# Self attention in a decoder layer: one matmul per block of scores, and V held in four column tiles

## The chip, the cores and the metric

The program runs on one core of a Trainium2 chip. Its engines work side by side and are tied together by semaphores: TensorE (PE in the profile, with PEld for the loading of its stationary operand), VectorE (DVE), ScalarE (ACT), GpSimd (POOL) and the queues that issue DMA (SP). The metric is the device time of one execution in microseconds (us), as the median of several runs.

## What is computed

A decoder layer on x of 8 sequences x 256 tokens x 256 channels: a state-space block, a cross attention, then `x + attention(rmsnorm(layernorm(x)))` and a mixture of experts. The change touches the self attention only:

```python
q = (x @ wq).reshape(B, S, 16, 16).transpose(0, 2, 1, 3)   # 16 heads of 16
k = (x @ wk).reshape(B, S, 4, 16).transpose(0, 2, 1, 3)    # 4 kv heads
v = (x @ wv).reshape(B, S, 4, 16).transpose(0, 2, 1, 3)
q, k = q * cos + _rotate_half(q) * sin, k * cos + _rotate_half(k) * sin
k, v = jnp.repeat(k, 4, axis=1), jnp.repeat(v, 4, axis=1)
scores = jnp.einsum('bhqd,bhkd->bhqk', q, k) / 4.0
scores = jnp.where(causal, scores, -jnp.inf)
attn = jax.nn.softmax(scores, axis=-1)
out = jnp.einsum('bhqk,bhkd->bhqd', attn, v)
return out.transpose(0, 2, 1, 3).reshape(B, S, D) @ wo
```

## The kernel before

The batch is worked off in four groups of two sequences (512 tokens, `GN`). Each group runs three stages one after the other, `stage_mamba`, `stage_cross` and `stage_attention`; a last stage does the experts for all groups. So everything said of `stage_attention` happens four times, and each stage is a block of its own in which every engine has one list of instructions that it works off in order.

Numbers are held as pairs: a value rounded to the format fp32r (`high`) and the rest (`low`), so that products of pairs come near fp32. A plain fp32 matmul appears in the profile as two records, a fp32r matmul or a transpose as one.

`stage_attention` has a head, a loop and a tail.

*Head.* TensorE projects q, k, v for four token tiles t. VectorE rotates q and k into `rot` (two buffers), ScalarE rounds them (`split`), GpSimd takes the rests (`ks`, `qs`), TensorE turns them (`turn_first`).

*Loop.* It has `NHD` = 32 head steps n: kv head m = n // 8, sequence b = n % 8 // 4, head of the group r = n % 4. Per step:

- `scores(n)` on TensorE: q of four heads lies in 128 rows (head, high or low, 16). A copy masked to head r (`qv`, made by GpSimd at L1270) is stationary, and two repeated forms of k (`kv`, parts 0 and 1) are moving, so two fp32r matmuls for each of two query tiles, four in all, 128 or 256 columns long (the causal half is left out).
- `masked(n)` on VectorE: two instructions that add the causal mask, scale and find the row maximum (L1595). ScalarE takes the exponentials (L1507, L1510).
- `turn(n)` on TensorE: three fp32 transposes of the probabilities into a bank (L1355); `place(n)` copies them to `pt`, on ScalarE for even n (L1518) and on VectorE for odd n (L1603). `pt` has four buffers.
- `values(n)` on TensorE: the turned probabilities are stationary, V of all four kv heads with a column of ones each is moving (68 columns), three fp32 matmuls (L1367). After each pair of steps VectorE's `normalise` inverts the sums (128x4) and multiplies (128x64) into `ot`.

TensorE's order in iteration n is `scores(n + 2)`, `turn(n)`, sometimes `build` (q or k of the next kv head), `values(n - 1)`. At n = 8 to 16 VectorE also does steps of the next group's layer norm (`next_norm`), at n = 22 and 26 TensorE turns its result (`NEXT`).

*Tail.* The normalised heads are turned by TensorE (`turn_half`), rounded by ScalarE and VectorE, multiplied with `wo` (`project(0)` to `project(3)`), added, squared, normalised (`norm`) and stored; matmuls of the next group's first stage are put in between.

Of the kernel before, what the change touches and what calls it, by code (L numbers as in the profile page):

```python
# [13 lines left out]
P = 128  # L14
# [3 lines left out]
GT = 4  # L18
# [20 lines left out]
AVW = AD + 1  # L39
# [21 lines left out]
def constants():  # L61
# [7 lines left out]
    c[:, C_ROW:C_ROW + REP] = (i[:, None] % (REP * AD)) // AD == np.arange(REP)[None, :]  # L69
# [158 lines left out]
def load_weights(nc, ctx, I, W, RAWS, K, XN, ps, stored):  # L228
# [7 lines left out]
    with ExitStack() as own:  # L236
# [7 lines left out]
        @block.sync  # L244
        def _(sp):
            sp.dma_start(XN[:], I["x"][0]).then_inc(s["x_in"], 16)
            sp.dma_start(raw[:, :, CONV], I["win"][:, :, CONV]).then_inc(s["win_conv_in"], 16)
            sp.dma_start(raw[:, :, GATE], I["win"][:, :, GATE]).then_inc(s["win_gate_in"], 16)
            sp.wait_ge(s["small_in"], 144)
            for n in LATE:  # L250
                sp.dma_start(RAWS[n][:], I[n]).then_inc(s[f"{n}_in"], 16)
            sp.wait_ge(s["x_in"], 16)
            sp.sem_inc(stored, 32)
# [515 lines left out]
def stage_cross(nc, ctx, g, W, RAWS, K, XN, XG, CX, KL, ps, s, w, last):  # L769
    with ExitStack() as own:  # L770
# [220 lines left out]
        def _(act):  # L991
# [50 lines left out]
            for n in range(2 * NU + 4):  # L1042
# [109 lines left out]
def stage_attention(nc, ctx, g, I, W, K, XN, XG, RAW, rows_of, ps, s, weights_in, last):  # L1152

    weights, at_rows, at_out = rows_of
    with ExitStack() as own:
# [19 lines left out]
        ra, rb = sb("ra", [P, 2, NR * AD]), sb("rb", [P, 2, NR * AD])  # L1175
        rot = sb("rot", [P, 2, NR * AD])
        ks = sb("ks", [P, GT, AKV, 2, AD], FR)
        v = sb("v", [P, GT, AKV, AVW])


        if g == NG - 1:
            qv = sb("qv", [P, 2, REP, GN], FR)
        kv = sb("kv", [P, 2, 2, GN], FR)
        qb = rot[:].rearrange("p a b -> p (a b)")[:, 0:GN]
        kT = sb("kT", [P, GN], FR)
        repeat = sb("repeat", [P, 2 * AKV, 2 * REP, AD], FR)
        NB = 3
        pp = sb("pp", [P, 4, NB * P])
        nm = sb("nm", [P, 4, QT])
        pt = sb("pt", [P, 4, NB * P])  # L1190
        rc = sb("rc", [P, 2, 2 * QT])
        ot = sb("ot", [P, GT, AH * AD])
# [13 lines left out]
        early = pt[:, 3, 0:QT * P]  # L1206

        def first_q(hf):

            return early if hf == 0 else qb[:, QT * P:GN]  # L1210
# [5 lines left out]
        def rows(r):  # L1216

            return K["const"][:, C_ROW + r:C_ROW + r + 1]
# [5 lines left out]
        def turned(bank):  # L1224
            return bank[:].rearrange("p (k n) -> p k n", k=KD)

# [22 lines left out]
        def _(pool):  # L1249
            pool.memset(v[:, :, :, AD], 1.0).then_inc(s["ones_set"], 1)  # L1250
            pool.tensor_copy(repeat[:], identr.bitcast(F32).rearrange("p (a d) -> p a d", d=AD).unsqueeze(2)
                             .to_broadcast([P, 2 * AKV, 2 * REP, AD])).then_inc(s["repeat_set"], 1)
            for t in range(GT):

                pool.wait_ge(s["qk_high"], 2 * t + 2)
                q = rot[:, t % 2, 0:AH * AD].rearrange("p (g d) -> p g d", g=AKV)
                k = rot[:, t % 2, AH * AD:NR * AD].rearrange("p (g d) -> p g d", g=AKV)
                pool.tensor_tensor(ks[:, t, :, 1, :], k, ks[:, t, :, 0, :].bitcast(F32), ALU.subtract).then_inc(s["qk_low"], 1)
                pool.tensor_tensor(qs[:, t, :, 1, :], q, qs[:, t, :, 0, :].bitcast(F32), ALU.subtract).then_inc(s["qk_low"], 1)
            for hf in range(2):  # L1260
                pool.wait_ge(s["first_q_placed"], hf + 1)
                for r in range(FIRST, REP):
                    pool.tensor_scalar(qv[:, 0, r, cols(hf)], first_q(hf), rows(r), None,
                                       ALU.mult).then_inc(s["q_masked"], 1)
            for m in range(1, AKV):
                pool.wait_ge(s["built_placed"], 3 * m - 2)
                if m >= 2:
                    pool.wait_ge(s["scores_ready"], PER * (m - 1))
                for r in range(REP):
                    pool.tensor_scalar(qv[:, m % 2, r, :], qb, rows(r), None,  # L1270
                                       ALU.mult).then_inc(s["q_masked"], 1)

        @block.tensor
        def _(pe):
# [11 lines left out]
            def turn_first(hf):  # L1286

                pe.wait_ge(s["qk_low"], 2 * QT * (hf + 1))
# [4 lines left out]
                for t in range(QT):  # L1293
                    ins = pe.transpose(QB[hf][:, t * P:(t + 1) * P].bitcast(FR),
                                       qs[:, hf * QT + t, 0].rearrange("p a b -> p (a b)"), identr)
                ins.then_inc(s["first_q_built"], 1)

            def repeat_first(hf):
# [4 lines left out]
                for part in range(2):  # L1303
                    ins = pe.matmul(VB[hf][:, part * QT * P:(part + 1) * QT * P],
                                    repeat[:, part].rearrange("p a d -> p (a d)"), kT[:, cols(hf)], start=True, stop=True)
                ins.then_inc(s["first_kv_built"], 1)

            def build(i):
# [4 lines left out]
                else:  # L1313
                    pe.wait_ge(s["first_q_placed"], 2)
                    pe.wait_ge(s["first_masked"], 2 * FIRST)
                if what:
                    pe.matmul(BB[:], repeat[:, 2 * m + what - 1].rearrange("p a d -> p (a d)"), kT[:], start=True,
                              stop=True).then_inc(s["built_ready"], 1)
                    return
                for t in range(GT):  # L1320
                    ins = pe.transpose(BB[:, t * P:(t + 1) * P].bitcast(FR), qs[:, t, m].rearrange("p a b -> p (a b)"), identr)
                ins.then_inc(s["built_ready"], 1)

            def scores(n):
                m, b, r = where(n)
                if m == 0:
                    if r < FIRST:
                        pe.wait_ge(s["first_masked"], FIRST * b + r + 1)
                    else:
                        pe.wait_ge(s["q_masked"], (REP - FIRST) * b + r + 1 - FIRST)  # L1330
                    if r == 0:
                        pe.wait_ge(s["first_kv_placed"], b + 1)
                else:
                    if n % PER == 0:
# [856 lines left out]
```

## Time and profile before

| | us |
|---|---|
| median of 3 runs (1341.07 to 1345.21) | 1342.6 |
| the profiled execution: its time | 1341.4 |
| the profiled execution: span from first to last instruction | 1339.6 |
| one self-attention stage of the four, from its first TensorE work to the end of its tail (935 to 1022) | 87 |
| of it the loop, from the first head's probabilities to the output projection | 51 |

The times are of executions; busy times and starts are of the profiled one. A line L1345 is line 1345 of the kernel above. Busy time of TensorE is a union of records that overlap, since matmuls are pipelined: what counts for a chain is the distance from one start to the next, and rows that carry start times are read that way. A bracket behind a row gives idle time ahead of it and what ended that.

### The profile page before, as it was taken

Reading aid. Unit: us, or ns where it says so; the run is one execution under the profiler, and the core shown is the slowest. Engines: PE = TensorE matmul, PEld = TensorE weight load, DVE = VectorE, ACT = ScalarE, POOL = GpSimd, SP = SyncE. Lnnn points to the kernel's source line nnn. Section 1 sums busy time; section 2 is a strip of 40 time slices with the busy share of each in tenths; the row PEclk is TensorE's granted clock in tenths of the full one; section 3 lists DMA queues with packets and bytes.
Section 4 is the critical chain, followed back from the end, with each engine's and each line's share of the span. In section 5 each row is a group of like instructions: output and inputs, shape, how many; then the busy total and the mean of one; then the engine's idle time right before and its main releaser. Section 6 shows DMA issues by size and latency. Waiting matters only on the chain. (4 is left out here: it accounts for less than half of the span.)

```text
span 1339.6 us, 24169 instructions
## 1 busy us (share of the span) xinstructions
PE 1189.9 (89%) x7674; PEld 1005.6 (75%) x7674; DVE 893.1 (67%) x2863; ACT 688.7 (51%) x1759; POOL 439.6 (33%) x469
## 2 busy tenths in 40 slices
PE   5888988989899899889989989898995589999997
PEld 4676778957677797677778867677894568888886
DVE  6766757767575677666767766585687875555553
ACT  4638816653585475537717663684575123323322
POOL 2306515140243431314415140242430283333332
PEclk9988999989999999999999989899997599999999
DMA  6016500010561001026400010651701012222221
GB/s 259 1 41 150 126 17 1 1 63 1 120 153 43 17 2 64 1 59 149 109 17 1 1 63 1 144 139 49 284 2 35 12 21 40 33 40 41 33 40 24
DMA packets 45657, 80.30 MB, mean 60 GB/s; under 512 B 8448, under 2 KB 18176, under 8 KB 45024
## 3 DMA queue, kind: packets, MB, share of 16 engines
q1 hardware_dynamic: 37376, 69.19, 19.1%
q0 software_dynamic: 6720, 9.18, 4.3%
q8 instruction: 66, 1.08, 0.4%
q10 hardware_dynamic: 1440, 0.39, 0.2%
q14 instruction: 55, 0.45, 0.1%
HBM read 28.01 MB, written 8.78 MB: 27 GB/s over the span
## 5 line engine op out<-in xcount | busy, mean ns | idle before, releaser
L864 POOL TENSOR_TENSOR b_pp<-b_pp,b_rc 128x512 f32<-128x512 f32 x128 | 133.0, 1042 | 249.6 <-DVE b_rc L1085 249.5
L1046 ACT ACTIVATE b_pp<-b_pp,b_nm 128x256 f32<-128x256 f32 x256 | 127.9, 501 | 38.2 <-DVE b_nm L1079 37.3
L1079 DVE CUSTOM_DVE_ANT_0 b_pp<-bank,mask 128x256 f32<-128x256 f32 x256 | 97.8, 421 | 60.5 <-PE bank L910 59.7
L1367 PE MATMUL bank<-c_v,c_pt 128*128 128x68 f32 x768 | 102.1, 269 | 4.4 <-DVE c_pt L1603 4.0
L1791 POOL DMA_INDIRECT out<-e_ys,e_ids x35 | 56.4, 1612 | 144.9 <-DVE e_ys L2034 144.7
L1367 PEld LDWEIGHTS bank<-c_v,c_pt 128*128 128x128 f32 x768 | 97.3, 191 | 8.1 <-DVE c_pt L1603 7.2
L1905 ACT ACTIVATE e_th<-bank 128x512 f32<-128x512 f32 x35 | 21.0, 601 | 153.7 <-PE bank L101 153.7
L99 PE MATMUL bank<-e_up_low,e_xh 128*128 x210 | 90.1, 429 | 7.6 <-DVE e_xl L207 6.0
L1270 POOL TENSOR_SCALAR c_qv<-c_rot,const 128x512 fp32r<-128x512 f32 x48 | 74.3, 1568 | 64.4 <-ACT c_rot L1483 64.4
L1345 PE MATMUL bank<-c_kv,c_qv 128*128 128x128 f32 (+1 forms) x512 | 89.1, 298 | 0.0
L1595 DVE CUSTOM_DVE_ANT_0 c_pp<-bank,const 128x128 f32<-128x128 f32 (+1 forms) x256 | 79.9, 349 | 11.2 <-PE bank L1345 10.8
L908 PE MATMUL bank<-k_low_twice,b_qst 128*128 128x256 f32 x256 | 73.9, 312 | 15.0 <-DMA b_qst<-b_ql 13.4
L101 PE MATMUL bank<-e_up_high,e_xh 128*128 x210 | 84.3, 401 | 0.0
L100 PE MATMUL bank<-e_up_high,e_xl 128*128 x210 | 83.8, 399 | 0.0
L922 PE MATMUL bank<-const,b_pp 128*128 128x128 f32 x512 | 78.2, 276 | 2.7 <-POOL b_pp L864 2.7
L196 PE MATMUL bank<-identr 128*128 128x512 f32 x184 | 54.2, 445 | 28.9 <-PEq L770 16.1
L2017 DVE SCALAR_TENSOR_TENSOR e_th<-e_th,bank 128x512 f32<-128x512 f32 x70 | 38.7, 554 | 59.5 <-ACT e_th L1905 52.4
L908 PEld LDWEIGHTS bank<-k_low_twice,b_qst 128*128 128x128 f32 x256 | 49.6, 194 | 37.1 <-DMA b_qst<-b_ql 16.0
L1507 ACT ACTIVATE c_pp<-c_pp,c_nm 128x128 f32<-128x128 f32 x128 | 51.4, 402 | 48.9 <-DVE c_nm L1595 48.3
L934 PE MATMUL bank<-b_pt,b_va 128*64 128x256 f32 x512 | 69.4, 392 | 1.5 <-issue 1.5
L1355 PE MATMUL bank<-const,c_pp 128*128 128x128 f32 x384 | 63.3, 274 | 5.4 <-ACT c_pp L1510 5.4
L196 PEld LDWEIGHTS bank<-identr 128*128 128x128 f32 x184 | 38.2, 216 | 39.0 <-issue 16.8
(410 smaller groups left out, 3646.0 us busy)
## 6 DMA issues: line engine op xcount, KB each, us to landing
b_kst<-b_kh SPq DMA_DIRECT2D x128, 128.0 KB, 2.3
k_low_twice<-b_kl SPq DMA_DIRECT2D x128, 128.0 KB, 2.4
b_qst<-b_ql SPq DMA_DIRECT2D x64, 128.0 KB, 2.3
raw_up<-in_w SPq DMA_DIRECT2D x4, 768.0 KB, 10.1
raw_down<-in_w SPq DMA_DIRECT2D x4, 768.0 KB, 11.8
XN<-in_x SPq DMA_DIRECT2D x5, 512.0 KB, 3.3
context<-in_ctxT SPq DMA_DIRECT2D x4, 512.0 KB, 5.9
mask<-in_mask SPq DMA_DIRECT2D x4, 512.0 KB, 6.3
```

Of the source, the lines that this page charges most:

```text
L99: pe.matmul(out, ah, bl, start=start, stop=False)
L100: pe.matmul(out, al, bh, start=False, stop=False)
L101: return pe.matmul(out, ah, bh, start=False, stop=stop)
L196: pe.matmul(bank[:].rearrange("p (a b) -> p a b", b=P), K["identr"][:], K["identr"][:].unsqueeze(1).to_broadcast([P, GN // P, P]), start=T ...
L864: pool.tensor_tensor(pp[:, n % PB], pp[:, n % PB], rc[:, n % PB].unsqueeze(2).to_broadcast([P, QT, S]), ALU.mult).then_inc(s["probs_normal ...
L908: pe.matmul(out, qst[:, j % 2, hp, tokens(b, qt)], klst[j % 2][:, hp, b * S:(b + 1) * S], start=True, stop=False)
L922: ins = pe.transpose(T2[n % 2][:, kt * S + qt * P:kt * S + (qt + 1) * P], pp[:, n % PB, qt, kt * P:(kt + 1) * P], ident)
L1046: act.activation(pp[:, n % PB, qt, :], pp[:, n % PB, qt, :], ACT.Exp, bias=nm[:, n % PB, qt:qt + 1], scale=-1.0, accum_out=sums[:, n % PB, ...
L1079: dve.tensor_tensor_reduce(out=pp[:, n % PB, qt, :], in0=S2[n % 2][:, qt * S:(qt + 1) * S], in1=mask[:, b * QT + qt, :], scale=-1.0, scala ...
L1345: ins = pe.matmul(SB[n % 3][:, qt * P:qt * P + w], qv[:, m % 2, r, at:at + P], kv[:, m % 2, part, b * S:b * S + w], start=part == 0, stop= ...
L1367: ins = pe.matmul(OB[u % 2][:, at:at + AKV * AVW], pt[:, n % 4, i * P:(i + 1) * P], v[:, b * QT + kt].rearrange("p a b -> p (a b)"), start ...
L1595: dve.tensor_tensor_reduce(out=pp[:, n % 4, w], in0=SB[n % 3][:, w], in1=causal[:, (QT - 1 - qt) * P:QT * P], scale=-AD ** -0.5, scalar=3e ...
```

## The change

- **Scores.** k is masked instead of q. Each head now has 64 rows: q high, q low, q high, q low against k high, k high, k low, k low, so that all four products come from one matmul. Two heads share 128 rows; `kv` holds two copies of k, each with the other head's rows zeroed (ScalarE does that with a scale per row while it copies). `scores(n)` has two matmuls instead of four, and GpSimd's masking of q is gone.
- **Head.** For this, q is written doubled: ScalarE's `split` writes two pieces of 256 columns per token tile instead of one, and GpSimd subtracts two instead of one.
- **Values.** `values(u)` runs once for four heads, behind step n = 4u + 5. V (32 columns: 16 of V, 16 zeros, or the other way round) is stationary, the turned probabilities of head r are moving, and head r writes to partitions 32r to 32r + 31: four column tiles of 128 x 32. Ones in place of V give the sums in the same layout. That is 16 fp32 matmuls per four heads, 8 of them 256 and 8 of them 128 columns long. `pt` has eight buffers.
- **Heads.** They come out turned, two kv heads m in one bank of 128 partitions x 256 tokens, with the sums in the bank's other half. `scale_heads` on VectorE inverts 128x256 sums and multiplies 128x256, four times per stage: at its iterations n = 16, 20 and 32, and once behind the loop. ScalarE rounds the result, GpSimd takes the rest. `turn_half` on heads, their roundings in the tail and `normalise` are gone; the rows of `wo` are loaded in another order by eight smaller DMAs.
- **Copies.** `place(n)` is on ScalarE for even n and for n = 6 to 14, on VectorE otherwise.
- `project_conv(0)` and `project_dt` of the next group change places in the tail.

```diff
-                    for part in range(2):
-                        ins = pe.matmul(SB[n % 3][:, qt * P:qt * P + w], qv[:, m % 2, r, at:at + P],
-                                        kv[:, m % 2, part, b * S:b * S + w], start=part == 0, stop=part == 1)
+                    ins = pe.matmul(SB[n % 3][:, qt * P:qt * P + w], qv[:, m % 2, r // 2, at:at + P],
+                                    kv[:, m % 2, r % 2, b * S:b * S + w], start=True, stop=True)
...
-            def values(n):
-                u, hp = n // 2, n % 2
-                b = where(n)[1]
...
-                for qt, i, kt in ((0, 0, 0), (1, 1, 0), (1, 2, 1)):
-                    at = (hp * QT + qt) * AKV * AVW
-                    ins = pe.matmul(OB[u % 2][:, at:at + AKV * AVW], pt[:, n % 4, i * P:(i + 1) * P],
-                                    v[:, b * QT + kt].rearrange("p a b -> p (a b)"), start=kt == 0, stop=kt == qt)
+            def values(u):
+                m, b, _ = where(REP * u)
+                for r in range(REP):
+                    pe.wait_ge(*placed(REP * u + r))
+                if u in (4, 5):
+                    pe.wait_ge(s["heads_scaled"], u - 3)
+                out = [OB[b][r * 2 * AD:(r + 1) * 2 * AD] for r in range(REP)]
+                one = ones[:, m % 2].rearrange("p a d -> p (a d)")
+                first, last = m % 2 == 0, m % 2 == 1
+                for r in range(REP):
+                    pe.matmul(out[r][:, 0:S], v[:, b * QT, m, :], pt[:, (REP * u + r) % VB_, 0:2 * P], start=first, stop=False)
+                for r in range(REP):
+                    pe.matmul(out[r][:, S:2 * S], one, pt[:, (REP * u + r) % VB_, 0:2 * P], start=False, stop=False)
+                for r in range(REP):
+                    pe.matmul(out[r][:, P:S], v[:, b * QT + 1, m, :], pt[:, (REP * u + r) % VB_, 2 * P:NB * P], start=False, stop=False)
+                for r in range(REP):
+                    ins = pe.matmul(out[r][:, S + P:2 * S], one, pt[:, (REP * u + r) % VB_, 2 * P:NB * P], start=False, stop=last)
                 ins.then_inc(s["values_ready"], 1)
...
+            for n in range(NHD + 2):
+                if n + AHEAD < NHD:
+                    scores(n + AHEAD)
                 if n < NHD:
                     turn(n)
...
-                if n >= 1:
-                    values(n - 1)
+                if n >= 5 and (n - 5) % REP == 0:
+                    values((n - 5) // REP)
...
+            def scale_heads(e):
+                dve.wait_ge(s["values_ready"], (3, 4, 7, 8)[e])
+                if e >= 2:
+                    dve.wait_ge(s["heads_low"], e - 1)
+                ch.link(dve.reciprocal(inv[:], OB[e % 2][:, S:2 * S]))
+                dve.tensor_tensor(prod[:, e % 2], OB[e % 2][:, 0:S], inv[:], ALU.mult).then_inc(s["heads_scaled"], 1)
```

TensorE in the loop, before (scores, the three transposes, a build of k and the values of one head):

```order
L1345 MATMUL bank<-c_kv,c_qv 128x128 x2
L1345 MATMUL bank<-c_kv,c_qv 128x256 x2
L1355 MATMUL bank<-const,c_pp 128x128 x3
L1317 MATMUL bank<-c_kT,c_repeat 128x512
L1367 MATMUL bank<-c_v,c_pt 128x68 x3
```

TensorE after, at step n = 5: the values of four heads stand in one piece between the turn of head 5 and the scores of head 8.

```order
L1356 MATMUL bank<-c_kv,c_qv 128x128
L1356 MATMUL bank<-c_kv,c_qv 128x256
L1365 MATMUL bank<-const,c_pp 128x128 x3
L1378 MATMUL bank<-c_pt,c_v 32x256 x4
L1380 MATMUL bank<-c_pt,c_ones 32x256 x4
L1382 MATMUL bank<-c_pt,c_v 32x128 x4
L1384 MATMUL bank<-c_pt,c_ones 32x128 x4
```

So TensorE goes on to the next scores only behind 16 matmuls.

VectorE before, at n = 15 and 16 (ISA rows are the two masking instructions and the reading of their maxima, c_xr is the layer norm's last step, c_rc the inverted sums):

```order
L1632 TENSOR_SCALAR c_xr<-XN,c_mvn,c_rstn 128x256 x2
L1611 RECIPROCAL c_rc<-bank 128x4
L1612 TENSOR_TENSOR c_ot<-bank,c_rc 128x2x2x16
L1595 ISA c_pp,c_nm<-bank,const 128x128
L1595 ISA c_nm 128x1
L1595 ISA c_pp,c_nm<-bank,const 128x256
```

VectorE after, at n = 16 and 17: `scale_heads(0)` stands ahead of the masking of head 17.

```order
L1635 TENSOR_SCALAR c_xr<-XN,c_mvn,c_rstn 128x256 x2
L1617 RECIPROCAL c_inv<-bank 128x256
L1618 TENSOR_TENSOR c_prod<-bank,c_inv 128x256
L1602 ISA c_pp,c_nm<-bank,const 128x128
L1602 ISA c_nm 128x1
L1602 ISA c_pp,c_nm<-bank,const 128x256
L1602 ISA c_nm 128x1
L1610 COPY c_pt<-bank 128x384
```

So one wide inversion has taken the place of narrow ones, and the masking is queued behind it.

VectorE at the end of the loop after the change (c_pt is `place(29)`, then `place(31)`, c_ln the first addition of the tail):

```order
L1610 COPY c_pt<-bank 128x384
L1617 RECIPROCAL c_inv<-bank 128x256
L1618 TENSOR_TENSOR c_prod<-bank,c_inv 128x256
L1610 COPY c_pt<-bank 128x384
L1617 RECIPROCAL c_inv<-bank 128x256
L1618 TENSOR_TENSOR c_prod<-bank,c_inv 128x256
L1657 TENSOR_TENSOR c_ln<-c_ln,bank 128x256 x2
```

So `scale_heads(2)` stands ahead of the last copy, and `scale_heads(3)` ahead of the first addition.

## Rows read from the trace of the kernel before

**Rows 1.** The page: span, and busy time of each engine.

```profile
span 1339.6 us, 24169 instructions
PE 1189.9 (89%) x7674; PEld 1005.6 (75%) x7674; DVE 893.1 (67%) x2863; ACT 688.7 (51%) x1759; POOL 439.6 (33%) x469
```

**Rows 2.** Busy time by stretch: stretch, length, then PE, PEld, DVE, ACT, POOL, PEclk.

```profile
210.60:261.90 51.30, 49.98 (x435) 48.94 (x435) 37.87 (x188) 37.72 (x91) 18.79 (x13) 1.00 0.01 2
...
957.70:1008.90 51.20, 49.83 (x434) 48.78 (x434) 37.97 (x188) 37.73 (x91) 18.80 (x13) 1.00 0.12 46
```

**Rows 3.** Chain that ended last, one head step: start us, us, what.

```profile
988.45 0.51 PE bank L1345 x4
988.95 0.33 PE bank L1355 x3
989.28 0.62 PE bank L1367 x6
```

**Rows 4.** Timeline, fourth stage's loop ends: start us, us, engine, line.

```profile
957.24 0.51 ACT L1510 ACTIVATE c_pp<-c_pp,c_nm 128x256 f32<-128x256 f32 x1
...
1006.13 0.51 ACT L1510 ACTIVATE c_pp<-c_pp,c_nm 128x256 f32<-128x256 f32 x1
...
1008.94 0.37 PE L99 MATMUL bank<-awo_low,c_parts 128*128 128x256 f32 x1
```

**Rows 5.** Timeline of TensorE in cross attention: transposes, column tiles of 64, scores.

```profile
882.78 0.60 PE L922 MATMUL bank<-const,b_pp 128*128 128x128 f32 x4
883.31 0.44 PE L934 MATMUL bank<-b_pt,b_va 128*64 128x256 f32 x2
...
884.01 0.39 PE L934 MATMUL bank<-b_pt,b_va 128*64 128x256 f32 x2
884.32 0.39 PE L908 MATMUL bank<-k_low_twice,b_qst 128*128 128x256 f32 x1
```

**Rows 6.** Timeline of VectorE, then ScalarE, one head step of the loop.

```profile
965.90 0.55 DVE L1603 COPY c_pt<-bank 128x384 f32<-128x384 f32 x1
966.37 0.28 DVE L1595 CUSTOM_DVE_ANT_0 c_pp<-bank,const 128x128 f32<-128x128 f32 x1
...
966.58 0.42 DVE L1595 CUSTOM_DVE_ANT_0 c_pp<-bank,const 128x256 f32<-128x256 f32 x1
...
966.69 0.40 ACT L1507 ACTIVATE c_pp<-c_pp,c_nm 128x128 f32<-128x128 f32 x1 [0.17 <-DVE c_nm L1595]
967.04 0.51 ACT L1510 ACTIVATE c_pp<-c_pp,c_nm 128x256 f32<-128x256 f32 x1
967.45 0.47 ACT L1518 ACTIVATE c_pt<-bank 128x384 f32<-128x384 f32 x1
```

**Rows 7.** VectorE by tile or line: inversions with ns min/median/max; an addition's mean.

```profile
L1948 DVE RECIPROCAL e_sm<-e_sm x1: 252/252/252, 1029.4 to 1029.4; 128x16 f32<-128x16 f32 x1
...
L670 DVE RECIPROCAL a_den<-a_den x4: 352/353/353, 27.1 to 779.6; 128x32 f32<-128x32 f32 x4
...
L1656 DVE TENSOR_TENSOR c_ln<-c_ln,bank 128x256 f32<-128x256 f32 x4 | 1.7, 417 | 0.6 <-PE bank L101 0.6
```

**Rows 8.** Timeline of the head: GpSimd's rests, and VectorE's rotation beside them.

```profile
947.19 0.32 POOL L1258 TENSOR_TENSOR c_ks<-c_rot,c_ks 128x64 fp32r<-128x64 f32 x1 [10.92 <-ACT c_parts L1459]
947.47 0.74 POOL L1259 TENSOR_TENSOR c_parts<-c_rot,c_parts 128x256 fp32r<-128x256 f32 x1
...
947.54 1.02 DVE L1584 TENSOR_TENSOR c_rot<-c_ra,c_rb 128x320 f32<-128x320 f32 x1
```

**Rows 9.** Timeline of the tail: the third output projection, and the norm's first instruction.

```profile
1012.46 0.39 PE L99 MATMUL bank<-awo_low,c_parts 128*128 128x256 f32 x1 [1.41 <-DVE c_parts L207]
...
1012.33 0.16 DVE L133 TENSOR_SCALAR c_nt<-c_ss 128x2 f32<-128x2 f32 x1
```

**Rows 10.** TensorE after a long idle: a timeline row, and its clock by stretch.

```profile
107.33 0.58 PE L908 MATMUL bank<-k_low_twice,b_qst 128*128 128x256 f32 x1 [3.19 <-DMA b_qst<-b_ql]
...
105.90:112.70 6.80, 5.37 (x19) 4.79 (x20) 2.24 (x7) 3.41 (x10) 3.72 (x3) 0.50 0.80 184
```

More of the change, by code:

```diff
@@ L38 @@
 AQKV = (AH + 2 * AKV) * AD
-AVW = AD + 1
 RMS_EPS = 1.1920928955078125e-07
@@ L1225, in turned, with by_scalar, placed @@
             return bank[:].rearrange("p (k n) -> p k n", k=KD)
+        def by_scalar(n):
+            return n % 2 == 0 or 6 <= n <= 14
+        def placed(n):
+            mine = [i for i in range(n + 1) if by_scalar(i) == by_scalar(n)]
+            return s["probs_placed_by_scalar" if by_scalar(n) else "probs_placed_by_vector"], len(mine)
         def where(n):
@@ L1260, in _ @@
[L1260 to L1271, printed above, removed]
+                for x in range(2):
+                    pool.wait_ge(s["qk_high"], 3 * t + 2 + x)
+                    pool.tensor_tensor(doubled(x, t)[:, :, :, :, 1, :], rotated(x, t), doubled(x, t)[:, :, :, :, 0, :].bitcast(F32),
+                                       ALU.subtract).then_inc(s["qk_low"], 1)
@@ L1273, in _ @@
+            for e in range(4):
+                pool.wait_ge(s["heads_high"], e + 1)
+                pool.tensor_tensor(heads[:, e // 2, 1, e % 2 * S:(e % 2 + 1) * S], prod[:, e % 2],
+                                   heads[:, e // 2, 0, e % 2 * S:(e % 2 + 1) * S].bitcast(F32), ALU.subtract).then_inc(s["heads_low"], 1)
         @block.tensor
@@ L1302, in repeat_first @@
                     pe.wait_ge(s["first_kv_placed"], hf)
-                for part in range(2):
-                    ins = pe.matmul(VB[hf][:, part * QT * P:(part + 1) * QT * P],
-                                    repeat[:, part].rearrange("p a d -> p (a d)"), kT[:, cols(hf)], start=True, stop=True)
+                ins = pe.matmul(VB[hf][:, 0:QT * P], repeated[:, 0], kT[:, cols(hf)], start=True, stop=True)
                 ins.then_inc(s["first_kv_built"], 1)
@@ L1314, in build @@
                     pe.wait_ge(s["first_q_placed"], 2)
[L1315 to L1318, printed above, removed]
+                if what == 2:
+                    pe.matmul(BB[:], repeated[:, m], kT[:], start=True, stop=True).then_inc(s["built_ready"], 1)
                     return
                 for t in range(GT):
-                    ins = pe.transpose(BB[:, t * P:(t + 1) * P].bitcast(FR), qs[:, t, m].rearrange("p a b -> p (a b)"), identr)
+                    ins = pe.transpose(BB[:, t * P:(t + 1) * P].bitcast(FR), pair(t, m, what), identr)
                 ins.then_inc(s["built_ready"], 1)
@@ L1633, in next_norm @@
                                           ALU.subtract, ALU.mult).then_inc(s["next_normed"], 1)
-            for n in range(NHD + 3):
+            for n in range(NHD + AHEAD + 1):
                 if n < NHD:
```

255 lines of the change are left out of this document (117 added, 138 removed).

## The prediction, made before the changed kernel ran

> **What bounds the kernel now.** I read the page's busy times first, then busy time by stretch, then the chain of waits inside the loop, and at last the timelines. TensorE is busy for 89% of the span [rows 1], but a change in one stage is priced in that stage. In the loop of a self-attention stage TensorE is busy for 49.8 to 50.0 of 51.3 us, at full clock; VectorE and ScalarE for 38 each, GpSimd for 19 [rows 2] (first and last of the four loops). The chain agrees: in a steady step it never leaves TensorE, and a step is 0.51 (scores) + 0.33 (turn) + 0.62 (values) = 1.46 us [rows 3]. So less TensorE work can shorten the loop, until another engine, or the order in which they wait for each other, sets its pace. From the end of head 0's exponentials (957.24 + 0.51 = 957.75) to the first output projection (1008.94) the loop takes 51.2 us [rows 4]. My sum is made on this stretch, four times, against the profiled execution's 1341.4; its span is 1339.6, the rest lies around it. The median of the runs is 1.2 above it and gets the same difference.
>
> **Engine loads after the change.** TensorE per four heads: scores 4 x 0.25 (half of 0.51), turns 4 x 0.33, and values. Their price is bounded by the nearest rows, the two column tiles of the cross attention [rows 5]: four fp32 matmuls of 256 columns, eight records. The first two start at 883.31, the last two at 884.01, so records come in pairs and three pairs take 0.70; with 0.05 for the first load a pair takes 0.215. Two tiles thus run abreast. If four do, `values` costs 4 x 0.215 for its 256-column passes and 4 x 0.107 for the 128-column ones, 1.29 in all. Around it stands a change of layout: four transposes at 0.11 before the first pair (882.78 to 883.31 = 0.53) leave 0.09, and 884.01 + 0.215 to 884.32 leaves 0.10. So 1.29 + 0.05 + 0.19 = 1.53 per four heads, 0.38 per head against 0.62. If the tiles took turns in pairs, the matmuls would cost 2.58, and one after the other 5.2. I take 1.29, since rows 5 show a whole pair at once, and keep the ends for the rivals.
>
> That makes TensorE's load 3.85 per four heads, with builds 4.2, against 5.8. ScalarE's is 4 x (0.29 + 0.41) + 2 x 0.37 = 3.5 (starts in rows 6; neighbours overlap by 0.1), and with builds 4.5. VectorE's is 4 x (0.21 + 0.35) + 2 x 0.47 = 3.2 [rows 6]. By loads alone a step would fall to about 1.1.
>
> **The chain through the block of values** is longer than any load. Take 0 as the end of the exponentials of head n = 4u + 5. The turn starts at 0.05 and is issued by 0.44; values from 0.53; 1.29 + 0.05 + 0.10 later, at 1.97, TensorE is free for `scores(n + 3)`, because the order put it behind the block; VectorE has them 0.43 later (0.25, and 0.18 until the last column is out, an estimate from rows 3), at 2.40. ScalarE starts on a mask 0.32 after VectorE did (966.37 to 966.69) and its second part 0.35 after the first; that ends 0.51 later, at 3.58 [rows 6]. It then copies head n + 1 (held 0.37, to 3.85) and does head n + 4: 0.29 + 0.51, ending at 4.65. Then the next block begins. ScalarE waits for about 1 us of that, TensorE for 0.7. So 4.65 per four heads, 1.16 per head, where it was 1.46 plus builds.
>
> **The wide inversion.** Before, VectorE inverted 128x4. The trace has inversions of 16 columns at 252 ns and of 32 at 352 [rows 7], 6.25 ns more per column. Extended to 256 columns that is 0.352 + 224 x 0.00625 = 1.75 us. From below, a 128x256 addition from a bank takes 0.42 [rows 7]; an inversion so cheap would contradict the slope. I take 1.75 and add the multiplication: `scale_heads` holds VectorE for 2.2. At n = 16 it stands ahead of the masking of head 17, and at n = 20 ahead of head 21, each time the last head before a block of values. Counted as above: 2.40, masking of head 20 until 2.95, scaling until 5.15, then 0.32 + 0.35 + 0.51: 6.3 instead of 4.65. At n = 16 two steps of the layer norm (0.65) come on top: 7.0. At n = 32 it can start only when the block of step 29 is done (2.05), ends at 4.25, and `place(31)` (0.55) and the last block wait behind it: the first projection starts 4.25 + 0.55 + 0.05 + 1.44 = 6.3 after head 29.
>
> The Trainium skill (VectorE: DVE Perf Modes, "First, the fixed hardware budget") says that this inversion runs as an iterative divide with a repeat count of 8; at its 0.96 GHz that would be an estimate of 2.1 us for 256 columns. By that each of the four scalings of a stage costs 0.4 more, and the forecast would be 6 us later. The measured slope is 6 of those cycles per column, and the measurement decides here.
>
> **The sum for the loop.** Head 0 to 5, where ScalarE's load with two copies and two builds decides: 5 x 0.70 + 2 x 0.37 + 2 x 0.49 = 5.2. Three periods without scaling: 4.7 + 5.0 (copies and a double build of k fill ScalarE's wait) + 4.65. Heads 9 to 13, with the first root step of the norm on VectorE and a build: 5.4. Two with scaling: 7.0 + 6.3. End: 6.3. Together 44.6, against 51.2: 6.6 less. That GpSimd no longer masks q costs nothing and gains nothing by itself; it only takes a neighbour away from VectorE.
>
> **Head.** Per token tile ScalarE writes 256 columns more (0.3) and GpSimd subtracts 256 more (0.7). GpSimd's pieces now fill 1.7 of a cadence of 2.0, and VectorE's rotation, which took 1.02 beside GpSimd [rows 8], will meet it more often: GpSimd ends about 0.75 later. Behind it three fewer ScalarE passes stand ahead of the first exponentials, worth 0.7. I take 0, between -0.5 and +1.5 (if GpSimd always goes first).
>
> **Tail.** Gone are the turn of the heads and two passes of 0.6 and 0.7. Added behind the last block are the scaling 2.2, ScalarE's rounding 0.4, GpSimd's rest 0.74 [rows 8] and three hand-overs: the third projection starts 3.6 after the first. Before it was 1012.46 - 1008.94 = 3.5 [rows 9]. The norm's chain began at 3.4 [rows 9]; its additions now stand behind the scaling, at 2.3, and need 0.7 and a square of 0.6: 3.65. So +0.25. The eight smaller DMAs of `wo` and the cleared V lie beside work of the first stages and of the projections; I put them at nothing. Should the store's queue be late, a microsecond once.
>
> Per stage 6.6 - 0.25 = 6.35 less, times four 25.4: 1341.4 - 25.4 = 1316, and **1317 us** for the median.
>
> **Rivals.**
>
> *Column tiles don't run four abreast: slower.* A tile's second pass can't start before its first has ended, and if TensorE kept strictly to the written order, the next tile's first pass would wait for that second one to start. Then each fp32 matmul costs one pass, 8 x 0.215 + 8 x 0.107 = 2.58 instead of 1.29. The block stands on the chain in all eight periods: +10.3 per stage, +41 in all, 1358 us. It decides from 2.1 us per block on (25.4 / 32 = 0.79 more), where the gain is gone. Against it: rows 5, where the same order with two tiles gave pairs from the first record on. For it: no row shows more than two tiles. The Trainium skill (TensorE: Matmul & The Clock Gate, "Part 3: Packing small matmuls") says that packed matmuls of different tiles run together but start and end in program order; by that rule this rival would hold. The trace of the cross attention speaks against it: its last pair started 0.70 after the first record, where the rule would make that about 0.9.
>
> *The clock falls.* TensorE now idles for about 2 us ahead of the blocks behind a scaling. After an idle of 3.19 us it ran at the lower of its two levels, 1.2 GHz [rows 10]; after one of 1.41 [rows 9] it did not. If it fell at both places, I reckon 2 us lost each time (TensorE's work on the chain of a period, 2.2 us, runs twice as long): 8 x 2 = 16, 1333 us.
>
> *The inversion is as cheap as an addition.* 1.35 less three times in the loop and about once in the tail: 5.4 per stage, 1295 us.
>
> *The saving doesn't reach the loop*, because head or builds take more than I reckon, up to 1.5 per stage: 1323, which is inside the forecast's own range.
>
> **How the numbers follow.** The forecast, 1305 to 1328 by plus or minus 0.3 us per period: 0.64. Column tiles taking turns, 1330 to 1358 and slower in most of it: 0.12. The clock: 0.10. The cheap inversion: 0.08. Something else, both ways: 0.06. The range 1296 to 1337 holds the forecast, the clock, and most of the cheap inversion. About 0.3%, 4 us, is what a measurement of this kernel can tell from no change: faster 0.87, within 0.04, slower 0.09, of which nearly all is the first rival.
>
> **What would show it.** Right: in the loop's timeline the four tiles of a group start within some 10 to 30 ns, and the block takes 1.3 to 1.5 us from first start to next scores; inversions of 128x256 near 1.75; exponential ends 4.6 to 4.7 apart per four heads in plain periods, 6.3 to 7.0 in the two with a scaling; loop 44 to 45. Wrong: a block of 2.6; a clock under 1.00 in the loop's stretch; VectorE or ScalarE without idle time there, which would mean that a load, not the chain, sets the pace; GpSimd's last rest in the head more than 1.5 us late.

## The result and the profile after

The changed kernel takes **1331.3 us** (median of 4 runs, 1328.2 to 1331.6) beside 1343.6 for the kernel before (4 runs): a ratio of **0.9907 [0.9888, 0.9925]**, 12.3 us faster. The forecast was 1317, 25 to 26 us faster. The direction holds, and the time lies in the stated range of 1296 to 1337, but above the forecast's own 1305 to 1328; the gain is just under half of what was forecast. The profiled execution took 1328.2 us.

The page, span and busy times, as in [rows 1]:

```profile
span 1326.4 us, 24036 instructions
PE 1145.7 (86%) x7686; PEld 930.1 (70%) x7686; DVE 886.0 (67%) x2743; ACT 696.0 (52%) x1803; POOL 376.5 (28%) x453
```

The four loops, from the end of head 0's exponentials to the first output projection, as in [rows 2] (stretch, length, then PE, PEld, DVE, ACT, POOL, PEclk, DMA share, GB/s):

```profile
210.38:258.19 47.81, 40.05 (x446) 31.28 (x446) 35.86 (x161) 39.19 (x99) 2.19 (x3) 0.93 0.01 2
456.15:503.72 47.57, 39.92 (x445) 31.24 (x445) 35.74 (x161) 39.19 (x100) 2.20 (x3) 0.93 0.01 2
702.24:748.78 46.54, 37.73 (x445) 28.90 (x446) 35.58 (x161) 38.79 (x100) 2.19 (x3) 0.99 0.01 2
947.66:995.24 47.58, 39.90 (x445) 31.21 (x445) 35.75 (x161) 39.19 (x99) 2.21 (x3) 0.93 0.13 49
```

TensorE lost 10 to 12 us of work per loop and GpSimd 16.6, as meant, but the loop fell only from a mean of 51.3 to one of 47.4, where 44.6 was forecast. Two things are new: the granted clock, 1.00 before [rows 2], is 0.93 in three loops; and ScalarE now works 39.2 of 47.6 us. The fourth loop again, cut where the exponentials of heads 0, 5, 9, 13, 17, 21, 25 and 29 end:

```profile
947.66:953.59 5.93, 5.88 (x31) 5.55 (x32) 2.97 (x16) 5.57 (x15) 0.00 (x0) 0.58 0.99 379
953.59:958.73 5.14, 4.51 (x60) 3.63 (x59) 3.93 (x22) 4.90 (x13) 0.00 (x0) 1.00 0.02 6
958.73:964.41 5.68, 4.75 (x58) 3.60 (x57) 4.45 (x28) 5.46 (x15) 0.00 (x0) 1.00 0.00 0
964.41:971.87 7.46, 5.36 (x62) 4.06 (x60) 6.97 (x28) 5.59 (x16) 0.00 (x0) 1.00 0.01 2
971.87:978.24 6.37, 4.94 (x57) 3.77 (x57) 5.33 (x21) 5.14 (x15) 0.74 (x1) 1.00 0.00 1
978.24:983.33 5.09, 4.80 (x56) 3.66 (x56) 3.34 (x19) 5.09 (x15) 0.74 (x1) 1.00 0.02 5
983.33:988.09 4.76, 4.56 (x57) 3.63 (x56) 4.09 (x22) 4.22 (x13) 0.00 (x0) 1.00 0.00 0
988.09:995.24 7.15, 5.09 (x75) 3.29 (x74) 4.67 (x13) 3.21 (x8) 0.74 (x1) 0.89 0.01 2
```

Read the lengths against the forecast's periods (5.2, 4.7, 5.4, 7.0, 6.3, 5.0, 4.65, 6.3): the first and the last row are far off and are the two with a clock under 1.00; the three at 5.14, 5.68 and 7.46 are 0.3 to 0.5 long. In the second, third and sixth row ScalarE is busy for 95 to 100% of the time; the forecast's plain period had it waiting for about 1 us.

The four stages, from their first norm to their last, gained 13.3 us together (324.3 to 311.0) and the span 13.2: in this pair of executions nothing was won or lost elsewhere, and the eight DMAs of `wo` show no cost. The time outside the stages isn't that steady between kernels: 1015.3 before, 1015.4 here, but 1014.8 (e4) to 1021.3 (e2) in the experiments below, which change nothing there. So what an edit in the stage is worth is read from the stages first.

One block of values, timeline of TensorE:

```profile
972.41 0.64 PE L1378 MATMUL bank<-c_pt,c_v 128*32 128x256 f32 x8
972.86 0.61 PE L1380 MATMUL bank<-c_pt,c_ones 128*32 128x256 f32 x8
...
973.84 0.50 PE L1356 MATMUL bank<-c_kv,c_qv 128*128 128x128 f32 x2
```

Four tiles at once: eight records of 256 columns take 0.45 from first start to the next line's first start, and the next scores start 1.43 after the first start of the block. The single records of a pass start 7 ns apart (972.406, .413, .420, .426), its second pass at 972.646.

Head and end of the fourth stage, timeline of TensorE, with VectorE at the end:

```profile
944.83 0.36 PE L1313 MATMUL bank<-identr,c_ks 128*128 128x128 f32 x2 [1.48 <-POOL c_parts L1289]
...
947.71 0.90 PE L1365 MATMUL bank<-const,c_pp 128*128 128x128 f32 x3 [0.76 <-ACT c_pp L1523]
...
990.24 1.75 DVE L1617 RECIPROCAL c_inv<-bank 128x256 f32<-128x256 f32 x1
...
992.36 0.55 DVE L1610 COPY c_pt<-bank 128x384 f32<-128x384 f32 x1
...
993.05 0.64 PE L1378 MATMUL bank<-c_pt,c_v 128*32 128x256 f32 x8 [2.06 <-DVE c_pt L1610]
993.48 0.98 PE L1380 MATMUL bank<-c_pt,c_ones 128*32 128x256 f32 x8
...
995.24 0.58 PE L98 MATMUL bank<-awo_low,c_heads 128*128 128x256 f32 x1
...
998.88 0.39 PE L98 MATMUL bank<-awo_low,c_heads 128*128 128x256 f32 x1 [1.15 <-POOL c_heads L1293]
999.08 0.17 DVE L132 TENSOR_SCALAR c_nt<-c_ss 128x2 f32<-128x2 f32 x1 [0.84 <-ACT c_sq L1541]
```

In the head TensorE idles 1.48 us behind GpSimd's rests, has little to do, idles 0.76 and starts the loop at the lower level, 1.2 GHz: a turn takes 0.90, not 0.5. The third stage has the same wait of 1.48, starts its loop at full clock and reaches head 5 in 5.17. At the end of the fourth stage TensorE idles 2.06 us for VectorE's copy of head 31, which stands behind the third scaling; the block then drops to the lower level half-way through (0.64 for its first eight records, 0.98 for the next).

### The profile page after: what moved, and what is told of

Same layout as the page of the kernel before. It is cut to its first block and busy times, and to the rows that moved or that the text cites. A ratio compares the mean times of both kernels' runs of the same rounds, so it can differ in the third digit from the quotient of the medians.

```text
span 1326.4 us, 24036 instructions
## 1 busy us (share of the span) xinstructions
PE 1145.7 (86%) x7686; PEld 930.1 (70%) x7686; DVE 886.0 (67%) x2743; ACT 696.0 (52%) x1803; POOL 376.5 (28%) x453
## 5 line engine op out<-in xcount | busy, mean ns | idle before, releaser
L1365 PE MATMUL bank<-const,c_pp 128*128 128x128 f32 x384 | 68.6, 292 | 18.7 <-ACT c_pp L1523 11.8
L1293 POOL TENSOR_TENSOR c_heads<-c_prod,c_heads 128x256 fp32r<-128x256 f32 x16 | 11.7, 733 | 203.7 <-ACT c_heads L1505 203.7
L915 PE MATMUL bank<-b_kst,b_qst 128*128 128x256 f32 x256 | 67.5, 286 | 0.0
L651 DVE SCALAR_TENSOR_TENSOR a_cv<-bank,taps,a_cv 128x510 f32<-128x510 f32 (+2 forms) x72 | 53.5, 746 | 20.7 <-ACT a_cv L582 19.0
L195 PEld LDWEIGHTS bank<-identr 128*128 128x128 f32 x184 | 38.4, 217 | 39.2 <-issue 16.8
L1523 ACT ACTIVATE c_pp<-c_pp,c_nm 128x256 f32<-128x256 f32 x128 | 64.9, 507 | 0.0
L1365 PEld LDWEIGHTS bank<-const,c_pp 128*128 128x128 f32 x384 | 44.8, 147 | 28.2 <-ACT c_pp L1523 22.0
```

What stands on the lines that cost most here:

```text
L195: pe.matmul(bank[:].rearrange("p (a b) -> p a b", b=P), K["identr"][:], K["identr"][:].unsqueeze(1).to_broadcast([P, GN // P, P]), start=T ...
L1365: ins = pe.transpose(TB[n % 2][:, i * P:(i + 1) * P], pp[:, n % PB, i * P:(i + 1) * P], ident)
```

## Experiments

All start from the changed kernel (1331.3 us, ratio 0.9907). Ratios are to the kernel before on the same chip. Periods are from one stage at full clock unless said otherwise.

**e1, the last copy.**

```diff
-            return n % 2 == 0 or 6 <= n <= 14
+            return n % 2 == 0 or 6 <= n <= 14 or n == NHD - 1
...
+                if e == 3:
+                    dve.wait_ge(s["heads_scaled"], e)
```

> The copy of the last head (31) moves from VectorE, where it stands behind the third scaling, to ScalarE, which has nothing else to do there; the fourth scaling gets a wait for the third. Theory: the last period is long because the last block of values waits for VectorE (in the changed kernel it starts 2.33 us after TensorE's last turn, and runs its second half at half clock). Then the last block starts some 1.4 us earlier and entirely at full clock, the first projection follows GpSimd's rest of the third scaling and comes 1.5 us earlier, the third projection and the norm 2.1 us earlier: about -2.1 per stage, 1323 us, first projection 3.5 to 3.7 us after the end of head 31's exponentials (4.85 in the changed kernel's fourth stage). Rival 1: the rounding and the rest behind the scalings (ScalarE, GpSimd) set the end whatever the block does; then the third projection stays where it was and the time is 1331. Rival 2: only the clock is lost there: -0.6 per stage, 1329.

1326.1 us, 0.9883 [0.9866, 0.9899]. The end of its fourth stage, and the last period (from head 29) of its second:

```profile
990.83 0.64 PE L1378 MATMUL bank<-c_pt,c_v 128*32 128x256 f32 x8 [0.67 <-ACT c_pt L1500]
...
993.00 0.36 PE L98 MATMUL bank<-awo_low,c_heads 128*128 128x256 f32 x1 [0.66 <-POOL c_heads L1293]
...
995.91 0.19 PEld L98 LDWEIGHTS bank<-awo_low,c_heads 128*128 128x128 f32 x1 [1.51 <-POOL c_heads L1293]
...
495.59:501.34 5.75, 4.42 (x75) 2.89 (x75) 4.82 (x13) 3.60 (x10) 0.72 (x1) 1.00 0.01 3
```

The last period is 5.75 in all four stages, at full clock, and the third projection comes 2.91 after the first (3.64 before this edit). That is the theory, in place and size: 2.1 in the fourth stage, 0.76 of it clock. The four stages gained 8.0 us together (311.0 to 303.0), the kernel only 5, and the profiled span 2.2. The rest went outside them: that part takes 1021.2 in the profiled execution, 1015.4 in the changed kernel's. Between the second and the third stage, for one, it takes 170.8 at a mean clock of 0.94, where the changed kernel takes 168.1 at 0.96. So the lower clock is part of it; no run takes it apart.

**e2, the scalings three heads later.**

```diff
-        EVENTS, BUILDS = (2 * REP + 5, 3 * REP + 5, 6 * REP + 5), (0, 2, 3)
+        EVENTS, BUILDS = (2 * REP + 8, 3 * REP + 8, 6 * REP + 5), (0, 2, 3)
```

> The first and second scaling (inversion of 128x256 and multiplication, 2.2 us of VectorE) move three heads later, from ahead of the masking of the last head before a block of values to the place behind the masking of the two heads that VectorE does during a block. Theory: the chain of waits through the block sets the pace, VectorE idles 1.1 us behind those maskings, and the scalings cost so much only by their place; then the two periods that now take 7.45 and 6.38 fall to 5.6 to 6.2 and 5.0 to 5.8: together -2 to -3 per stage, -8 to -11 in all, 1320 to 1323 us. Rival: VectorE's load sets the pace, each scaling costs the same wherever it stands: 1331 us, with the same 13.8 us moved to other heads.

1331.7 us, 0.9921 [0.9904, 0.9937]: no gain. Heads 13 to 25 of its fourth stage:

```profile
969.19:974.61 5.42, 4.79 (x59) 3.70 (x58) 4.98 (x28) 5.42 (x15) 0.00 (x0) 1.00 0.02 3
974.61:981.41 6.80, 4.96 (x62) 3.96 (x61) 5.34 (x21) 5.11 (x14) 0.61 (x1) 1.00 0.01 1
981.41:988.17 6.76, 6.47 (x60) 4.47 (x58) 5.95 (x23) 5.12 (x14) 0.74 (x2) 0.75 0.02 4
```

Their sum is 18.98, in the changed kernel 18.92, close to the rival's forecast: the scalings cost about as much in the new place. The rival's reason doesn't hold as it stands, since VectorE idles 1.5 us in the second row. ScalarE waits 1.6 to 1.7 us in a period with a scaling and not at all in the one without; where it is busy throughout, it has no room to make up for what it waited. The last row has a clock of 0.75, and 0.75 to 0.76 in the other three stages. Its block takes 2.68 from first start to next scores, not 1.43, and the masking behind the scaling waits for these scores:

```profile
985.61 0.29 DVE L1602 CUSTOM_DVE_ANT_0 c_pp<-bank,const 128x128 f32<-128x128 f32 x1 [0.43 <-PE bank L1356]
```

This wait is 0.43 here and 0.13 to 0.53 in the other stages. So the clock costs something in that row, not settled exactly, but it hides no gain of 2 to 3 us.

**e3, TensorE kept busy in the head.**

```diff
-            keep_busy(pe, BB, K, 6)
+            keep_busy(pe, BB, K, 13)
```

> Seven more dummy matmuls of 512 columns fill the 1.7 us in which TensorE waits for GpSimd's rests in the head of each stage; nothing of the result changes. Theory: the lower clock at the start of three of the four loops (5.93 us from the exponentials of head 0 to those of head 5, against 5.17 in the one stage that had full clock there) comes from that wait; then all four stages read 5.1 to 5.3 and the time falls by 2 to 3 us, to 1328.5. Rival: the clock falls for the wait behind it (0.75 us until the first turn) or for the small work between: it stays at 0.50 there and the time at 1331.

1329.4 us, 0.9912 [0.9892, 0.9932]; by the kernel's time that is no proof of a gain. By stage it is: all four loops start at full clock and reach head 5 in 5.16 to 5.18. The third, at full clock throughout:

```profile
704.21:709.37 5.16, 3.96 (x30) 3.35 (x31) 2.78 (x15) 5.16 (x15) 0.00 (x0) 1.00 0.00 0
709.37:714.59 5.22, 4.59 (x60) 3.72 (x59) 3.93 (x22) 4.91 (x14) 0.00 (x0) 1.00 0.01 3
...
743.94:750.33 6.39, 4.33 (x75) 2.86 (x74) 4.67 (x13) 3.21 (x8) 0.73 (x1) 1.00 0.00 1
sum 46.12, PE 37.30 PEld 28.66 DVE 35.55 ACT 38.78 POOL 2.20; mean PE 4.66 PEld 3.58 DVE 4.44 ACT 4.85 POOL 0.28
```

So the changed loop at full clock takes 46.1, and in the fourth stage the clock cost 0.76 at the start and 0.76 at the end. In the first stage of this run the clock fell in the wait behind a scaling instead, and gave the gain back:

```profile
235.90:243.56 7.66, 6.23 (x57) 4.30 (x57) 5.37 (x21) 5.13 (x14) 0.73 (x1) 0.81 0.00 0
```

7.66 in place of 6.37: 1.3 us, at the very place where the forecast's clock rival put 2.

**e4, the scores ahead of the block.**

```diff
-                if n + AHEAD < NHD:
+                if n + AHEAD < NHD and n % REP != 2 or n == 2:
...
+                    if n + AHEAD + 1 < NHD:
+                        scores(n + AHEAD + 1)
                     values((n - 5) // REP)
```

> The scores of head n + 3 stand ahead of the block of values that follows the turn of head n, in place of behind it; all else keeps its order. Theory: the pace is the chain exponentials, turn, block, scores, masking, exponentials; with the scores ahead the maskings of three heads lie beside the block, and the period falls to the largest load, 4.2 to 4.5 per four heads in place of 4.8 to 5.2, in the six blocks that have scores behind them: -3 to -5 us per stage, 1312 to 1319. Rival 1: ScalarE's or VectorE's load already sets the pace: the same periods, 1329 to 1332. Rival 2: the scores of a new group of heads wait for the build that ScalarE copies last (heads 8, 16, 24), and hold the block up behind them on TensorE: half of the gain is lost, 1322 to 1327.

1323.4 us, 0.9878 [0.9843, 0.9913]. The six periods from head 5 to 29 in its fourth stage:

```profile
946.43:951.52 5.09, 4.85 (x62) 3.90 (x60) 3.95 (x22) 4.95 (x13) 0.00 (x0) 1.00 0.16 62
951.52:956.82 5.30, 4.53 (x56) 3.41 (x56) 4.43 (x28) 5.30 (x15) 0.00 (x0) 1.00 0.00 0
956.82:964.11 7.29, 5.35 (x62) 4.04 (x60) 6.88 (x28) 5.59 (x16) 0.00 (x0) 1.00 0.01 2
964.11:969.76 5.65, 4.87 (x57) 3.75 (x57) 5.33 (x21) 4.98 (x14) 0.73 (x1) 1.00 0.01 1
969.76:975.26 5.50, 4.72 (x56) 3.64 (x56) 3.33 (x19) 5.12 (x14) 0.74 (x1) 1.00 0.02 4
975.26:979.90 4.64, 4.52 (x56) 3.64 (x56) 3.92 (x20) 4.38 (x13) 0.00 (x0) 1.00 0.00 0
```

Against 5.22, 5.68, 7.46, 6.37, 5.08, 4.76 that is 1.1 less, not 3 to 5, and no period but the last comes near 4.5. The pace isn't the chain alone. The period from 21 to 25 grew: its block, at 971.38, now stands behind scores that wait for a build (rival 2):

```profile
970.96 0.49 PE L1356 MATMUL bank<-c_kv,c_qv 128*128 128x128 f32 x2 [0.60 <-ACT c_kv L1492]
```

Part of the kernel's gain is again the clock, full at three of the four loop starts here, where the changed kernel had one.

**e5, less work for ScalarE.**

```diff
+                w = slice(0, GN if m == 1 else 64)
...
-                    ins = act.activation(qv[:, m % 2, what, :], BB[:], ACT.Copy)
+                    ins = act.activation(qv[:, m % 2, what, w], BB[:, w], ACT.Copy)
```

(and in the same way for k.)

> Leaves out seven eighths of what ScalarE copies when it places the builds of the third and fourth group of heads (64 of 512 columns; four copies of q and four of k and their masks per stage), so that ScalarE has less to do and all else keeps its order and its waits; heads 16 to 31 are computed from old data. Theory: ScalarE's load sets the pace of the plain periods (in the changed kernel it is busy for 5.45 of the 5.67 us from head 9 to 13, and for all 5.10 from head 21 to 25). Then 9 to 13 falls by 0.4 to 0.55, to 5.1 to 5.25, and 21 to 25 by 0.6 to 0.8, to 4.3 to 4.5; the time to 1324 to 1327. Rival, the forecast's own: the chain through the block sets the pace and ScalarE waits 1 us in it; then both periods stay within 0.1 and the time at 1331.

1325.2 us (2 runs), 0.9864 [0.9828, 0.9899]. Heads 9 to 13 and 21 to 25:

```profile
465.02:470.44 5.42, 4.88 (x59) 3.72 (x58) 4.45 (x28) 4.84 (x15) 0.00 (x0) 1.00 0.01 3
...
484.26:489.02 4.76, 4.50 (x56) 3.64 (x56) 3.40 (x21) 4.38 (x14) 0.73 (x1) 1.00 0.01 3
```

ScalarE has 0.6 and 0.7 us less to do there; the periods fall by 0.26 and 0.32. Each side was half right: ScalarE's load does set these two periods, but the chain stands close below. 21 to 25 stops at 4.76, the length of 25 to 29, which has no builds. Of the kernel's time part is again the clock, full at three of the four loop starts.

**e6, the price of the inversion.**

```diff
-                ch.link(dve.reciprocal(inv[:], OB[e % 2][:, S:2 * S]))
+                ch.link(dve.tensor_copy(inv[:], OB[e % 2][:, S:2 * S]))
```

> Leaves out the inversion: a copy of the same 128x256 sums stands in its place (0.4 us of VectorE for 1.75), so the heads are scaled wrongly. The forecast priced a cheap inversion at 5.4 us per stage (1.35 in each of the two periods with a scaling, at the end, and once in the tail): 1310 us. Theory of the loads: 13 to 17 falls from 7.45 to 5.9 to 6.2 (VectorE's load there is 6.98), 17 to 21 from 6.4 to 5.1 to 5.3 (ScalarE's 5.1), the last period and the third projection by 1.35 each: 1309 to 1313. Rival: what a scaling costs is its order, the masking that waits behind it, and not its length; then under half of that, 1320 or more.

1310.3 us (2 runs), 0.9752 [0.9713, 0.9792]. Heads 13 to 17, 17 to 21 and the last period of its first stage:

```profile
226.23:232.35 6.12, 5.35 (x62) 4.06 (x60) 5.64 (x28) 5.58 (x15) 0.00 (x0) 1.00 0.01 3
232.35:237.59 5.24, 4.27 (x53) 3.31 (x54) 3.93 (x20) 4.97 (x15) 0.74 (x1) 1.00 0.00 0
...
247.49:252.66 5.17, 4.34 (x75) 2.87 (x74) 3.43 (x13) 3.21 (x8) 0.73 (x1) 1.00 0.02 5
```

1.34 and 1.13 less in the two periods and 1.2 at the end; behind the loop the norm's chain starts 2.67 after the first projection, 1.2 sooner than before this edit. A stage at full clock takes 71.5 from its first norm to its last, in e3 76.7: four times 5.2 is the kernel's 21 us, where the forecast's rival said 22. The inversion was priced right, at nearly its full length.

**e7, e8, what the findings are worth together.** e7 joins the edits of e1, e3 and e4; e8 adds

```diff
-        NORM = 8
+        NORM = 5
```

> The last copy on ScalarE, the scores ahead of the block and the seven dummy matmuls in the head, together. If the three act at different places, a stage takes 73.9 us from its first norm to its last (74.9 with the last copy moved at full clock, less 1.07 for the scores), where the changed kernel took 76.8 to 78.2: -15 us, 1316. Rival: TensorE, with more idle in other places, falls to the lower clock elsewhere (as with the last copy alone, where the stages gained 8 us and the kernel 5): 1319 to 1322.

> The same three edits, and the nine steps of the next layer norm that VectorE does between its maskings start at head 5 in place of head 8, so that they end before the first scaling. Theory of the loads: VectorE is busy for 6.98 of the 7.48 us from head 13 to 17, where four of the steps stand beside a scaling, and idles 1.2 us in each of the two periods before; then 13 to 17 falls from 7.3 to 6.0 to 6.4 and the periods before stay: -0.9 to -1.3 per stage, 4 to 5 us below the run without this edit. Rival: the masking behind the scaling waits for that alone, and the steps only move: under 1 us.

e7: 1317.4 us, 0.9807 [0.9787, 0.9827]; e8: **1316.4 us, 0.9798 [0.9779, 0.9818]**, the best of all. All eight loops run at full clock. In e7 the edits add up as expected. In e8 the rival holds, 0.9 us: 13 to 17 falls by 0.4, though VectorE now has room in it,

```profile
469.15:476.04 6.89, 5.35 (x62) 4.03 (x60) 5.12 (x20) 5.58 (x15) 0.00 (x0) 1.00 0.00 0
```

and 9 to 13 grows by 0.15. So VectorE's sum held 0.4 of that period and no more. That the masking behind the scaling holds the rest fits e2, where 13 to 17 takes 5.42 without the scaling.

**e9, e10, the order of ScalarE's copies.** e9 is e3 with

```diff
+                if n >= 2 and (n - 2) % PER == BUILDS[1] and (n - 2) // PER + 1 < AKV:
+                    built(3 * ((n - 2) // PER) + 1)
                 if n < NHD:
                     act.wait_ge(s["scores_masked"], 2 * n + 1)
```

(and the call behind the copy only for the other two builds). e10 joins it to e8, with the scores ahead at three blocks.

> On top of the seven dummy matmuls of e3, ScalarE places the second build of a group (q, 128x512) ahead of a head's exponentials in place of behind them and the copy that follows. Theory: in the period from head 5 to 9 TensorE is late because its third build waits for that copy (952.05, and the turn of head 5 starts 0.49 behind the exponentials and not 0.05); then the turn follows at 0.05 to 0.1 and the period falls from 5.21 to 4.75 to 4.85, the other periods stay: -0.4 to -0.5 per stage, 1327 to 1328. Rival: ScalarE's load (4.91 of 5.15 us there) sets that period whatever the order of its work: 5.15 to 5.25, and 1329 as e3.

> The edits of e8 and e9 together, with the scores ahead of the block only at the three blocks behind which no new group of heads starts (heads 9, 17 and 25), where they don't wait for a build. From the periods seen: 5 to 9 falls from 5.13 to 4.8, 21 to 25 from 5.51 to 5.1, 13 to 17 rises from 6.9 to 7.1, the others stay: loop 44.2 to 43.7, -2 us, 1314 to 1315. Rival: the blocks that lose their scores ahead (heads 13 and 21) lose 0.3 each and the kernel stays at 1316 to 1317.

e9: 1328.4 us, 0.9893 [0.9867, 0.9918]; e10: 1318.6, 0.9828 [0.9801, 0.9855]. In e9 the turn of head 5 follows at 0.05 and the period falls from 5.22 to 4.83, as said; but the next rises from 5.68 to 5.91:

```profile
461.66:466.49 4.83, 4.35 (x56) 3.33 (x56) 3.38 (x18) 4.83 (x13) 0.00 (x0) 1.00 0.00 0
466.49:472.40 5.91, 5.40 (x62) 4.06 (x60) 4.98 (x31) 5.41 (x15) 0.00 (x0) 1.00 0.01 3
```

ScalarE is busy for all of the first now: the wait went, the work moved on. And the clock took more than was left: in the third stage of e9 it fell in the wait behind a scaling,

```profile
725.26 0.88 PE L1365 MATMUL bank<-const,c_pp 128*128 128x128 f32 x3 [1.54 <-ACT c_pp L1525]
726.07 1.08 PE L1378 MATMUL bank<-c_pt,c_v 128*32 128x256 f32 x8
...
725.19:733.49 8.30, 7.69 (x57) 5.64 (x57) 5.38 (x21) 5.08 (x14) 0.73 (x1) 0.62 0.00 0
```

8.30 for 6.37, 1.9 us; in two loops of e10 the same, 7.2 to 7.3 for 5.65. Its other two loops take 43.8, the 43.7 expected.

## Why the prediction was right in direction and half in size

| part of a stage | forecast | changed kernel, 4th stage | at full clock (e3, 3rd stage) |
|---|---|---|---|
| head 0 to 5 | 5.2 | 5.93 | 5.16 |
| 5 to 9 | 4.7 | 5.14 | 5.22 |
| 9 to 13 | 5.4 | 5.68 | 5.68 |
| 13 to 17 | 7.0 | 7.46 | 7.46 |
| 17 to 29, three periods | 15.95 | 16.22 | 16.21 |
| end, to the first projection | 6.3 | 7.15 | 6.39 |
| loop | 44.6 | 47.58 | 46.12 |

**Right.** *The block of values*: forecast 1.34 and 0.10 from first start to next scores, measured 1.43. The rival of tiles taking turns is refuted: all four run together from the first record on. The Trainium skill (TensorE: Matmul & The Clock Gate, "Part 3: Packing small matmuls") has packed matmuls start and end in program order. The trace doesn't contradict that for whole matmuls, since the first passes of all four start within 20 ns. What it refutes is the prediction's reading, in which each pass counts by itself: then the second tile would have waited 240 ns, until the first one's second pass had started, and not 7. *The inversion*: forecast 1.75; 16 of them took

```profile
L1617 DVE RECIPROCAL c_inv<-bank x16: 1746/1752/1759, 231.3 to 995.4; 128x256 f32<-128x256 f32 x16
```

The slope from 16 and 32 columns [rows 7] carried to 256. The estimate worked out from the Trainium skill (VectorE: DVE Perf Modes, "First, the fixed hardware budget") was 2.1; the trace, with 1.75, doesn't agree with it. e6 shows that its place in the sum was right too. *The head*: the way from the first rotation to head 0's exponentials is unchanged (11.7 us), as forecast, but its clock isn't (below). *The third projection*, 3.64 after the first, forecast 3.6.

**The step that failed** is "The sum for the loop", 44.6. Three terms make the missing 12 us of the profiled execution:

1. *The clock, 5 us* (47.4 mean less 46.1, four times). The forecast gave it a chance of 0.10, nothing in the sum, and looked for it only behind the scalings. It fell at the two places where the forecast had itself counted a wait and taken it for time alone: behind GpSimd's later rests in the head, whose 0.75 it set against fewer ScalarE passes and called 0, and ahead of the last block behind `place(31)`. A fall cost 0.76 at the start and 0.4 to 1.0 at the end. e3 shows the first place, e1 the second. "After one of 1.41 it did not" [rows 9] was no bound: a wait of 1.48 with little work around it was enough.
2. *Periods at full clock, 6 us* (46.1 less 44.6, four times): per stage 1.0 in the four without a scaling and 0.5 in the two with one, nearly all of it from 13 to 17. "ScalarE waits for about 1 us of that" was wrong: it waits 0.2, 0.2, 0 and 0.5 in the four periods without a scaling (only the third was foreseen). "The turn starts at 0.05" behind the exponentials fails at three blocks. At head 5 TensorE is held by a build that waits for ScalarE's copy of the one before (e9: without it, 4.83). At heads 9 and 13 the turn needs the bank of heads 7 and 11, which ScalarE copies only after these exponentials, and at head 13 a build is late as well; the turns start 0.52 and 0.53 behind. At head 9, whose exponentials end at 958.73 (timeline of the changed kernel):

```profile
958.63 0.47 ACT L1500 ACTIVATE c_pt<-bank 128x384 f32<-128x384 f32 x1
...
959.25 0.52 PE L1365 MATMUL bank<-const,c_pp 128*128 128x128 f32 x3
```

No run moves that copy away, so its share is read from the trace only; e9, which frees the builds, still has the 0.52 at both heads. The one period free of both, 25 to 29, is 4.76 for 4.65. In the prediction's own words on what would show it wrong: "a load, not the chain, sets the pace"; e4 and e5 show that both set it: relieving the chain shortens five periods by 0.1 to 0.7, relieving ScalarE two by 0.3, and neither brings what it would bring alone.
3. *The tail, 1 us*: the norm's chain starts 3.84 after the first projection, not 3.65; two squares run one after the other where one was counted.

**The rivals.** Clock: 1333 was near the result, but by other places and as one of three terms; its price of 2 us behind a scaling was never paid in this trace, and was paid as 1.3 to 1.9 in e3, e9 and e10. "The saving doesn't reach the loop", up to 1.5 per stage by head or builds: that is the second term's size, though builds are only part of its cause. Inversion: not cheap, and worth 21 us if it were.

Still open: why the clock falls behind one wait and not behind an equal one. The wait of 2.06 to 2.17 at the end was followed by a fall in all four stages of the changed kernel, in two of four of e3, and in none of e4 and e5, which leave it as it is.

## What to carry to other kernels

When the engine that set the pace loses work, don't take the next bound from a chain or from loads alone: write both per period, with every copy and build counted on its engine, and where they lie close together (in two periods here within 0.3 of 5 us) expect half of the gain or less from relieving either. An engine that idles where it used to be full can fall to its lower clock, so each wait that a change opens on TensorE has a second price; filling the one in the head with dummy matmuls (0.23 us each) kept all loop starts at full clock here. Look at the last iteration by itself: one copy moved to another engine there was worth 2 us in a stage, part of it clock.

## What was not expected of the hardware

- Four column tiles of 32 ran together with starts 7 ns apart, and a pass of 256 columns took 0.22 us for all four, as it had for two [rows 5].
- The lower clock depends on more than the wait. With the wait in the head filled (e3, e7 to e10) none of 20 loops started at the lower level; unfilled (the changed kernel, e1, e2, e4 to e6) 12 of 24 did.
- The clock moves: what filled one wait let it fall at another place in the same stage (e3, first stage).
